# Attention on one core: cumulated decays spread from split rows, output projection in fp32, queries ahead of keys

**Profile.** The page is one execution under the profiler, slowest core; times in us unless marked ns, Lnnn a source line. Parts: engine busy times, 40 slices in busy tenths (PEclk is TensorE's granted clock), DMA queues, the critical chain, the costliest instruction groups (busy, mean ns, idle before and its releaser), DMA issues. The chain is left out here.

```text
span 1244.0 us, 21983 instructions
## 1 busy us (share of the span) xinstructions
PE 1100.0 (88%) x7179; PEld 977.9 (79%) x7179; DVE 871.3 (70%) x1771; ACT 691.8 (56%) x1164; POOL 456.2 (37%) x472
## 2 busy tenths in 40 slices
PE   3799789999999699999999999857988999999991
PEld 3588779999998578878878878746887898999981
DVE  5697366666666587987987976767973666666658
ACT  5544456666666255555555566455434666666640
POOL 3202356677763311111111111121032666777520
PEclk9999899999999799999999999969999999999996
DMA  7101465666563211101101000031014566666639
GB/s 245 65 1 42 128 216 189 193 192 192 194 186 102 72 34 35 35 0 34 34 0 34 0 2 1 1 119 52 1 53 135 174 194 195 197 194 199 178 121 335
DMA packets 89737, 136.02 MB, mean 109 GB/s; under 512 B 9124, under 2 KB 58184, under 8 KB 89672
## 3 DMA queue, kind: packets, MB, share of 16 engines
q1 hardware_dynamic: 74080, 94.13, 23.6%
q0 software_dynamic: 14976, 40.91, 10.6%
q10 hardware_dynamic: 616, 0.16, 0.1%
HBM read 102.14 MB, written 33.03 MB: 109 GB/s over the span
## 5 line engine op out<-in xcount | busy, mean ns | idle before, releaser
L913 PE MATMUL ffn_out_ps<-ffn_w_hi,ffn_h_hi 128*128 128x256 f32 x880 | 255.7, 291 | 14.5 <-DVE x L640 10.5
L913 PE MATMUL ffn_out_ps<-ffn_w_hi,ffn_h_lo 128*128 128x256 f32 x880 | 251.4, 286 | 0.0
L913 PE MATMUL ffn_out_ps<-ffn_w_lo,ffn_h_hi 128*128 128x256 f32 x880 | 251.4, 286 | 0.0
L418 POOL DMA_INDIRECT ffn_rows_in<-xn_rows,slot_tokens x156 | 179.2, 1149 | 193.7 <-issue 174.5
L426 POOL DMA_INDIRECT slot_y<-ffn_rows_out,slot_outs x156 | 172.7, 1107 | 157.9 <-DVE ffn_rows_out L651 119.8
L534 ACT ACTIVATE ffn_h_hi<-ffn_h 128x512 fp32r<-128x512 f32 (+1 forms) x248 | 138.2, 585 | 115.1 <-PE ffn_out_ps L913 115.0
L618 DVE TENSOR_TENSOR ffn_h_lo<-ffn_h,ffn_h_hi 128x512 fp32r<-128x512 f32 (+1 forms) x248 | 147.1, 628 | 77.2 <-ACT ffn_h_hi L534 77.0
L913 PEld LDWEIGHTS ffn_out_ps<-ffn_w_hi,ffn_h_hi 128*128 128x128 f32 x880 | 171.3, 195 | 17.1 <-issue 9.3
L913 PEld LDWEIGHTS ffn_out_ps<-ffn_w_lo,ffn_h_hi 128*128 128x128 f32 x880 | 171.5, 195 | 0.5
L913 PEld LDWEIGHTS ffn_out_ps<-ffn_w_hi,ffn_h_lo 128*128 128x128 f32 x880 | 171.1, 194 | 0.0
L525 ACT ACTIVATE ffn_h<-ffn_hid_ps,job_b 128x512 f32<-128x512 f32 (+1 forms) x184 | 111.8, 621 | 87.4 <-PE ffn_hid_ps L900 83.0
(11 more groups left out here) (315 smaller groups left out, 2519.9 us busy)
## 6 DMA issues: line engine op xcount, KB each, us to landing
ffn_w_in<-in_rw SPq DMA_DIRECT2D x92, 512.0 KB, 3.8
attn_expert_out<-slot_y SPq DMA_DIRECT2D x8, 1024.0 KB, 5.5
combine_got<-slot_y SPq DMA_DIRECT2D x8, 1024.0 KB, 11.9
ffn_b_in<-in_rb SPq DMA_DIRECT2D x46, 128.0 KB, 4.0
x<-in_x SPq DMA_DIRECT2D x4, 1024.0 KB, 7.3
ffn_w_in<-in_sw SPq DMA_DIRECT2D x8, 512.0 KB, 3.8
xn_rows<-ffn_early SPq DMA_DIRECT2D x8, 512.0 KB, 2.9
xn_rows<-ffn_h SPq DMA_DIRECT2D x8, 512.0 KB, 2.9
```

Source lines behind the costliest of these rows:

```text
L418: pool.indirect_dma_start(rows_in[j.at][:, t, :], None, dram["xn_rows"], bass.IndirectOffsetOnAxis(ap=k.slot_tokens[:, j.cols + t:j.cols + ...
L913: last = pe.matmul(out_ps[:, t // 2, (t % 2) * D:(t % 2 + 1) * D], h[:, c, t * P:(t + 1) * P], w2[:, c, :], start=(c == 0 and n == 0 and t ...
```

**Timings so far.**

| what | us |
|---|---|
| median of 3 runs (1246.32 to 1248.37) | 1246.4 |
| the profiled execution, and its span | 1245.71, 1244.0 |
| TensorE busy over the span | 1100.0 |
| one batch (632 to 674 us): TensorE busy of 42.00 | 39.85 |
| the same: VectorE, ScalarE, GpSimd busy | 35.93, 22.31, 8.04 |
| attention starts behind the expert layer: first transposes on TensorE | at 424.40 |
| start: triangle rounded on GpSimd (TensorE waits for it), 0.29 us | at 427.46 |
| first values' product of the first batch | at 440.12 |

**Computes.**

```python
gk = log_sigmoid(x @ Wgk + bgk) / 16.0          # one decay per token and head (4 heads)
gc = cumsum(gk, axis=-1)                        # within a chunk
A  = einsum(q * dk**-0.5, k) * where(mask, exp(gc[..., :, None] - gc[..., None, :]), 0)
o  = A @ v + (q * exp(gc)) @ S                  # S: state carried from chunk to chunk
on = o * rsqrt(mean(o * o) + eps) * gnorm_w
x  = x + (on * silu(x @ Wg)) @ Wo               # output projection
```

**Patch.**

- The decays of a batch (16 columns: four chunks of four heads) are laid out twice in a 128-column tile. Two fp32 products per batch cumulate them, once as columns and once as rows; VectorE splits the 16 rows into high and low parts, and one fp32r product per head and chunk with a 0/1 selector spreads a row to all partitions. GpSimd builds the selector at the start, and TensorE waits for it there.
- The output projection is four fp32 products from one copy of the turned output, in place of twelve fp32r products from a split one; the split of `wo_scaled` goes.
- Queries are made and copied before keys.
- The scaling of the first batch's rows moves behind the last addition of the expert layer.

```diff
         self.aggregate(dve, 0)
+
+    def rest(self, dve):
         self.scale(dve, 0)
-
-    def rest(self, dve):
-        pass
...
+            pool.memset(decay[:, :], 0.0).then_inc(const_made, 1)
+            pool.wait_ge(const_made, 4)
...
-            pool.tensor_copy(upto_hi[:, :], upto[:, :]).then_inc(upto_done, 1)
-            pool.wait_ge(wo_scaled_done, 1)
-            pool.tensor_copy(wo_hi[:, :, :], wo_scaled[:, :, :]).then_inc(wo_hi_done, 1)
-            pool.wait_ge(wo_hi_done, 1)
-            pool.tensor_tensor(wo_lo[:, :, :], wo_scaled[:, :, :], wo_hi[:, :, :].bitcast(F32), ALU.subtract).then_inc(wo_ready, 1)
+            pool.tensor_tensor(select[:, :, :], k.ident[:, 0:BY_HEAD].unsqueeze(2).to_broadcast([P, BY_HEAD, P]),
+                               k.ident[:, LOW_AT:LOW_AT + BY_HEAD].unsqueeze(2).to_broadcast([P, BY_HEAD, P]), ALU.add
+                               ).then_inc(selected, 1)
...
-                dve.tensor_scalar(decay[:, :, :], z_min[:, :, :], 1.0 / GLN, None, ALU.mult).then_inc(decay_made, 1)
-                dve.wait_ge(decay_made, b + 1)
-                dve.tensor_copy(decay_hi[:, :, :], decay[:, :, :]).then_inc(decay_hi_done, 1)
-                dve.wait_ge(decay_hi_done, b + 1)
-                dve.tensor_tensor(decay_lo[:, :, :], decay[:, :, :], decay_hi[:, :, :].bitcast(F32), ALU.subtract
-                                  ).then_inc(decay_done, 1)
+                for at in (0, LOW_AT):
+                    last = dve.tensor_scalar(decay[:, at:at + BY_HEAD], z_min[:, :, :].rearrange("p t h -> p (t h)"), 1.0 / GLN,
+                                             None, ALU.mult)
+                last.then_inc(decay_done, 1)
+
+            def cum_split(b):
+                dve.wait_ge(rows_summed, b + 1)
+                summed = k_ps[:, ROWS:ROWS + P]
+                lows = slice(LOW_AT, LOW_AT + BY_HEAD)
+                dve.tensor_copy(cum_rows[:, :], summed).then_inc(rows_hi_done, 1)
+                dve.tensor_copy(cum_col[:, :, :], k_ps[:, COL:COL + BY_HEAD].rearrange("p (t h) -> p t h", h=NH)
+                                ).then_inc(col_copied, 1)
+                dve.wait_ge(rows_hi_done, b + 1)
+                dve.tensor_tensor(cum_rows[lows, :], summed[lows, :], cum_rows[lows, :].bitcast(F32), ALU.subtract
+                                  ).then_inc(rows_split, 1)
...
             def gaps(b, c):
                 n = GT * b + c
-                dve.wait_ge(cum_done, n + 1)
-                dve.tensor_copy(cum_col[:, :], k_ps[:, COL:COL + NH]).then_inc(col_copied, 1)
-                dve.wait_ge(col_copied, n + 1)
+                dve.wait_ge(col_copied, b + 1)
...
-            def out_low(b, c):
-                n = GT * b + c
-                dve.wait_ge(oT_hi_done, n + 1)
-                dve.tensor_tensor(oT_lo[:, :], y_ps[:, :], oT_hi[:, :].bitcast(F32), ALU.subtract).then_inc(oT_split, 1)
...
                         begun.statistics(dve, b + 1)
-                    if tail:
-                        out_low(*tail)
+                    cum_split(b)
                 gaps(b, c)
                 decayed(b, c)
-                if tail and c:
-                    out_low(*tail)
...
-                for a, ps in enumerate((cum_ps, score_ps)):
+                for a, ps in enumerate((v_ps, g_ps)):
                     act.wait_ge(qk_done, 4 * b + a + 1)
-                    act.activation(kT[:, a, :], ps[:, :], ACT.Copy).then_inc(qk_copied, 1)
-                for a, ps in enumerate((v_ps, g_ps)):
-                    act.wait_ge(qk_done, 4 * b + a + 3)
                     act.activation(q_pad[0:DK, a, 0, :], ps[0:DK, :], ACT.Copy, scale=DK ** -0.5)
                     act.activation(q_pad[DK:P, a, 1, :], ps[DK:P, :], ACT.Copy, scale=DK ** -0.5).then_inc(qk_copied, 1)
+                for a, ps in enumerate((cum_ps, score_ps)):
+                    act.wait_ge(qk_done, 4 * b + a + 3)
+                    act.activation(kT[:, a, :], ps[:, :], ACT.Copy).then_inc(qk_copied, 1)
...
-                act.activation(oT_hi[:, :], y_ps[:, :], ACT.Copy).then_inc(oT_hi_done, 1)
+                act.activation(oT[:, :], y_ps[:, :], ACT.Copy).then_inc(oT_copied, 1)
...
-                for ps, at in ((cum_ps, 256), (score_ps, 384), (v_ps, 0), (g_ps, 128)):
+                for ps, at in ((v_ps, 0), (g_ps, 128), (cum_ps, 256), (score_ps, 384)):
...
                 else:
-                    pe.wait_ge(qk_copied, 4 * (b + 1))
+                    pe.wait_ge(qk_copied, 4 * b + 2)
+                if c == 0:
+                    if before(b, c, 1):
+                        pe.wait_ge(k_dec_done, n)
+                    pe.wait_ge(z_done, b + 1)
+                    pe.wait_ge(decay_done, b + 1)
+                    pe.matmul(k_ps[:, COL:COL + BY_HEAD], upto[:, :], decay[:, 0:BY_HEAD], start=True, stop=True)
+                    pe.matmul(k_ps[:, ROWS:ROWS + P], decay[:, :], upto[:, :], start=True, stop=True).then_inc(rows_summed, 1)
...
                 rows(v_ps[:, :], b, c, 512, 512).then_inc(v_done, 1)
-                if before(b, c, 1):
+                if c:
                     pe.wait_ge(k_dec_done, n)
-                if c == 0:
-                    pe.wait_ge(z_done, b + 1)
+                else:
+                    pe.wait_ge(rows_split, b + 1)
+                    pe.wait_ge(col_copied, b + 1)
+                    pe.wait_ge(qk_copied, 4 * (b + 1))
...
-                if c == 0:
-                    pe.wait_ge(decay_done, b + 1)
-                product(k_ps[:, COL:COL + NH], [(upto[:, :], decay[:, c, :])])
                 if c:
                     pe.wait_ge(cum_copied, n)
                 for h in range(NH):
-                    last = product(cum_ps[:, h * P:(h + 1) * P],
-                                   [(part[:, c, h:h + 1].to_broadcast([P, P]), upto_hi[:, :]) for part in (decay_hi, decay_lo)])
+                    last = pe.matmul(cum_ps[:, h * P:(h + 1) * P], select[:, NH * c + h, :], cum_rows[:, :], start=True, stop=True)
...
-                    pe.wait_ge(wo_ready, 1)
-                pe.wait_ge(oT_split, GT * b + c + 1)
-                product(y_ps[:, 0:D], [(o[:, h * P:(h + 1) * P], w[:, h, :]) for h in range(NH)
-                                       for o, w in ((oT_hi, wo_hi), (oT_hi, wo_lo), (oT_lo, wo_hi))]).then_inc(y_done, 1)
+                    pe.wait_ge(wo_scaled_done, 1)
+                pe.wait_ge(oT_copied, GT * b + c + 1)
+                product(y_ps[:, 0:D], [(oT[:, h * P:(h + 1) * P], wo_scaled[:, h, :]) for h in range(NH)]).then_inc(y_done, 1)
...
             pe.wait_ge(const_ready, 2)
-            pe.wait_ge(upto_done, 1)
+            pe.wait_ge(selected, 1)
             schedule(pe, slot, drain)
```

More of the change, by code:

```diff
@@ L1220, in attention @@
         wo_scaled, wgk, bgk = begun.wo_scaled, begun.wgk, begun.bgk
-        wo_hi, wo_lo = sb("wo_hi", [P, NH, D], F32R), sb("wo_lo", [P, NH, D], F32R)
         upto = sb("upto", [P, P])
@@ L1230, in attention @@
         z_log = sb("z_log", [P, GT, NH])
-        decay = sb("decay", [P, GT, NH])
+        BY_HEAD, LOW_AT = GT * NH, 32
+        decay = sb("decay", [P, P])
+        cum_rows = sb("cum_rows", [P, P], F32R)
+        select = sb("select", [P, BY_HEAD, P], F32R)
         kT = sb("kT", [P, 2, GN])
         q_pad = sb("q_pad", [P, 2, 2, GN])
-        decay_hi, decay_lo = sb("decay_hi", [P, GT, NH], F32R), sb("decay_lo", [P, GT, NH], F32R)
-        upto_hi = sb("upto_hi", [P, P], F32R)
         cum = sb("cum", [P, NH, P])
         cum_exp = sb("cum_exp", [P, 2, NH, P])
-        cum_col = sb("cum_col", [P, NH])
+        cum_col = sb("cum_col", [P, GT, NH])
         gap = sb("gap", [P, NH, P])
@@ L1257, in attention @@
         o_gated = sb("o_gated", [P, NH * DV])
-        oT_hi, oT_lo = sb("oT_hi", [P, NH * P], F32R), sb("oT_lo", [P, NH * P], F32R)
+        oT = sb("oT", [P, NH * P])
         cum_ps, score_ps, v_ps, g_ps = bank("cum"), bank("score"), bank("v"), bank("g")
         o_ps, s_ps, y_ps, k_ps = bank("o"), bank("s"), bank("y"), bank("k")
-        COL, GK = NH * DK, NH * DK + 16
-        decay_made, decay_hi_done = sem("decay_made"), sem("decay_hi_done")
-        upto_done, wo_hi_done, wo_ready, loaded = sem("upto_done"), sem("wo_hi_done"), sem("wo_ready"), begun.loaded
+        COL, GK, ROWS = NH * DK, NH * DK + BY_HEAD, NH * DK + 2 * BY_HEAD
+        rows_summed, rows_hi_done, rows_split = sem("rows_summed"), sem("rows_hi_done"), sem("rows_split")
+        selected, loaded = sem("selected"), begun.loaded
         w_ready, vg_w_ready, xn_done = begun.w_ready, begun.vg_w_ready, begun.xn_done
@@ L1283, in attention @@
         o_swished = sem("o_swished")
-        oT_done, oT_hi_done, oT_split, y_done, y_added = (
-            sem("oT_done"), sem("oT_hi_done"), sem("oT_split"), sem("y_done"), sem("y_added"))
+        oT_done, oT_copied, y_done, y_added = sem("oT_done"), sem("oT_copied"), sem("y_done"), sem("y_added")
         block = ctx.enter_context(nc.Block())
@@ L1321, in _ @@
```

(17 more changed lines are left out.)

**Estimate beforehand.** The prediction took TensorE, almost without a gap in attention, as the bound, with VectorE close behind. Batches 16, drain 1 and scaling 1, minus 6 at the start, gave about 12 us less: 1235 us, range 1229 to 1242.

**Effect.** New time over old: 0.9889, so faster.

| what | before, us | after, us |
|---|---|---|
| median of 4 runs each | 1247.38 | 1233.74 |
| ratio after to before, 95% interval | | 0.9889 (0.9865 to 0.9914) |
| the profiled execution, and its span | 1245.71, 1244.0 | 1235.99, 1234.3 |
| TensorE busy over the span | 1100.0 | 1091.8 |
| attention: first transposes to last addition | 424.40 to 817.45: 393.05 | 427.61 to 804.78: 377.17 |

The kernel became 1.1% faster. In the profiled pair the attention stage alone is 15.9 us shorter. The two expert layers, whose work is unchanged but for the place of one scaling, take the rest of the span: 850.9 us before and 857.1 us after (span less stage).

What follows compares the result with a forecast made beforehand.

Steps and rivals of the forecast that it cites:

- Queries ahead of keys: Attention, each batch: keys copied after queries should remove the 0.85 us that V's product waits for the copied queries.
- Four fp32 products for twelve fp32r: Output projection, each chunk: twelve products take 1.52 us, four fp32 products 1.72 us, so 0.2 to 0.3 us more.
- The projection's wait: Each second chunk: 0.80 us before the projection goes; a later wait for the gated output takes back about 0.3 us.
- The spread: Spreading cumulated decays: about 0.46 us less a chunk, 0.14 us column product leaves three of four; two sums add 0.4 a batch.
- VectorE keeping pace: Attention: VectorE, close behind TensorE, loses a 0.68 us subtraction a chunk and so does not hold TensorE up.
- the way to a slower end: VectorE and ScalarE, nearly saturated over three chunks, hold the batch at its present length: about 1250 us; chance of slower 0.06.
- The start: Start of attention: TensorE waits for the selector on GpSimd and goes on about 6 us later than before.
- the selector's price: GpSimd at the start: 2,048 elements a lane, priced from 1,024 taking 3.21 us, so 6.4 us from 427.5.
- The scaling behind the last addition: Scaling of the first batch's rows, moved: fills a VectorE wait and returns about 1 us of the start's loss.
- The drain: Work behind the last attention batch: the change gives about 1 us there.
- the steady batches: Attention batches: about 2.1 us less each, 17 us over eight, less in the first, say 15 to 16.

**Why the prediction was right, and which terms were off.**

The prediction said 1235 us, about 12 us less; 1233.74 us were measured, 13.6 us less (ratio 0.9889, 0.9865 to 0.9914). It is right in its size and in its main mechanism, but several of its terms are off and partly cancel.

The main cause of the gain is that a batch in the middle of the attention got 2.3 us shorter (47.1 to 44.8 us; there are eight batches), and that no one part of the change does it. With keys ahead of queries again a batch took 1.12 us more, with the old split projection 0.80 us more, with the old spread of the decays 1.02 us more. They add up to 2.94 us, over the 2.3, mostly because the old projection put back alone delays VectorE's new split of rows, 0.44 us that neither the kernel before nor the changed one has; the other 0.2 us is not traced.

- **Queries ahead of keys: 0.85 us a batch forecast.** V's product waited 0.85 us for the copied queries; the wait is gone, and putting the order back cost 1.12 us. Right, and a little too small: the idle time also breaks the overlap of the products around it, 0.26 us.
- **Four fp32 products for twelve fp32r: 0.2 to 0.3 us a chunk more forecast.** The four take 1.53 us in the first chunk (626.98 to 628.51) where the twelve took 1.41 (630.11 to 631.52), and V's product behind them 1.59 us where it took 1.40. Right, 0.3 us: the price lies partly in the instructions that follow.
- **The projection's wait: 0.80 us gone, 0.3 us taken back forecast.** The wait is gone; the one for the gated output grew from 0.51 to 0.89 us in the second chunk, 0.38 us. Right. Not foreseen was that it also came up in the fourth chunk, 0.31 us.
- **The spread: 0.6 us a chunk less, 0.4 us a batch more, VectorE keeping pace.** The instructions came out as forecast: 0.48 us for 0.92, and 0.36 us for the two sums (622.21 to 622.57). But with the old spread back a batch grew by 1.02 us only, while TensorE's wait for the gated output fell from 9.2 to 2.8 us over the stage without its start. VectorE doesn't quite keep pace: about half of this part's gain becomes a wait, which is in part the way to a slower end that the prediction named, VectorE and ScalarE near their limit over three chunks. In the kernel before, between the turned outputs of the second and the fourth chunk (637.19 to 656.20), VectorE was busy 18.47 of 19.01 us; ScalarE, with 9.86, was not near it. With VectorE's additions cut to 32 columns the fourth chunk's wait went, so there the amount of its work sets it. The second chunk's stayed: there TensorE waits for a sequence, VectorE's sum of squares, GpSimd's root (which ends 0.09 us before VectorE goes on) and the gated output, and the additions beside it don't matter.
- **The start: 6 us lost forecast, too much.** TensorE's first logits came 3.9 us later after the first transposes, and the first batch took only 1.55 us longer than before, as the gain of a batch, 2.3 us, stands against it. The step that failed is the selector's price: 2,048 elements were taken at the rate of GpSimd's subtraction, which made 1,024 in 3.21 us, but the selector took 4.03 us. The rate held a delay: VectorE's split of the rows ran beside that subtraction, and with no split beside it the same subtraction took 2.35 us. With TensorE's wait moved to the selector's first use, only 1.9 us of the first batch came back: VectorE's split of the rows took 4.51 us beside the selector (1.23 us in a later batch) and held TensorE for 1.44 us, and more of the products behind it ran at the lower clock (0.51 for 0.59 on the mean), 0.6 us. The Trainium skill, page "SBUF — State Buffer", section "Who interferes with whom", says that a VectorE instruction with two inputs in SBUF contends with a GpSimd instruction that reads SBUF, and that the port pair they share is an exclusive lock. The trace agrees: the selector ended at 434.85, and with 1.23 us behind it the split would end at 436.08; it ended at 435.93. Where the split began first, it took 1.22 us and the selector 4.59.
- **The scaling behind the last addition: 1 us back forecast, nothing found.** In all seven traces, old place or new, GpSimd's first instruction of the stage comes 5.83 or 5.84 us after the end of its last root in the expert layer, and TensorE's first transposes within 0.1 us of that. VectorE ended 3.2 us ahead of that in the kernel before and 4.4 us in the one after: it had time to spare, so its 1 us moved nothing. No run undid this part alone.
- **The drain: 1 us forecast, 0.23 us measured.** The waits for the low parts went (2.60 and 1.41 us before), but waits for the copy came (1.17 and 0.69 us), and at a mean granted clock of 0.65 the fp32 products there are longer: 3.78 us of records for the first row where 1.89 is what one takes in the middle of the stage at the full 2.4 GHz. The clock in the drain differs from trace to trace: at 0.86 to 0.89 the same drain took 11.9 to 12.7 us, and with the old projection 12.9 at 0.87. So at a like clock the change gives 0.2 to 1.0 us here.

So the steady batches gave a little more than forecast, 2.3 for 2.1 us, and 3.0 and 3.1 us in the seventh and eighth, where VectorE adds nothing; the start cost less; the scaling and the drain gave nearly nothing. These errors partly cancel: the stage itself gained 15.9 us where the sum said 12. That the times came within 1.6 us of the forecast is in part luck, as their interval runs from 10.7 to 16.8 us. In the profiled pair the stage is 15.9 us shorter and the unchanged expert layers 6.2 us longer; the latter scatter from trace to trace (850.9 to 857.1 us in six traces whose expert layers differ at most in the place of the scaling), by nearly half of the effect, so the split of the 13.6 us is read from the stage.

**What to carry to other kernels.**

Where an engine runs almost without a gap, a change of its order that removes a wait is worth the wait and a little more, and a saving of its instructions is worth only what the engine next in length leaves: undo each part alone and look at which wait takes up the difference. Price a constant that is built once by who waits for it and by what runs beside it, not by its length alone: moving the wait gave back only half here, mostly since the other engine's instruction was held up as well. And look what ran beside the row that a price is taken from. When several small terms are summed, check those at the edges of a stage against what really holds the edge.

**What the runs showed of the hardware that was not expected.**

- A row of four fp32 products of 256 columns took 1.53 us, 0.38 us each, less than the 0.43 us read from a single one between others; the twelve fp32r products they replace took 1.41 us. Part of the fp32 price shows in the first product behind them, which takes 0.2 us longer.
- GpSimd's tensor operation on 2,048 elements a lane took 4.03 us, and VectorE's subtraction beside it 4.50 us instead of 1.23; in the kernel before, GpSimd's 1,024 elements with VectorE's subtraction beside them took 3.21 us (2.35 with none beside), and the subtraction 1.94. Where VectorE's began first, by 0.09 us, it took 1.22 and GpSimd's 4.59.
- From GpSimd's last instruction of the expert layer to its first in the attention it is 5.83 or 5.84 us in every trace, whatever VectorE and TensorE do in between.
